# Expert layer with a transposed down projection and combine weights broadcast by DMA

## The diff under test

The down projection is computed transposed: slices of 128 columns of `dn` are stationary and `h` moves, 512 tokens at a time, so 12 matmuls a unit, and `out` has output columns on partitions. At the end ScalarE copies the four banks to `outT` in SBUF, TensorE turns them back with 16 transposes into the banks of `front` (which served as `up` and for the router), and VectorE adds from there. The biases are added in the same orientation.

The combine weights no longer pass through TensorE: `cwT` (64 experts x 1024 tokens) is stored once in DRAM (`cw_rows`), and for each expert unit SyncE loads two rows of it, each repeated over 64 partitions, into one of two `spread` buffers of 128 x 1024 floats. VectorE reads `spread` in place of `weight` and waits for its loading. `parts`, `cw_partsT` and `select` are gone with their transposes, copies and splits; the fp32 weights are turned behind unit 5, and the experts are taken in plain order of pairs. The core of the diff:

```diff
-    def turn_parts(pe):
-        pe.wait_ge(parts_done, 1)
-        pe.wait_ge(ready, 1)
-        for h in range(2):
-            for c in range(TC):
-                last = pe.transpose(banks.bitcast(BF16)[0:3 * HALF, h, c * P:(c + 1) * P],
-                                    parts[:, c, h, :, :].rearrange("p a e -> p (a e)"), g.ident16[:, :])
-            last.then_inc(parts_turned, 1)
-
     def turn_weights(pe):
+        pe.wait_ge(kept, 1)
         for c in range(TC):
-            if c % 4 == 0:
-                pe.wait_ge(r.parts_copied, c // 4 + 1)
             last = pe.transpose(banks[0:E1, c // 4, c % 4 * P:(c % 4 + 1) * P], exps[:, c, :], g.ident[:, :])
...
-    def copy_parts(act):
-        for h in range(2):
-            act.wait_ge(parts_turned, h + 1)
-            act.activation(r.cw_partsT[:, h, :], banks.bitcast(BF16)[0:3 * HALF, h, :], ACT.Copy).then_inc(r.parts_copied, 1)
-
     def copy_weights(act):
         act.wait_ge(cw_turned, 1)
+        act.wait_ge(ready, 1)
         act.activation(r.cwT[0:E1, :], banks[0:E1, :, :], ACT.Copy).then_inc(r.cw_copied, 1)
...
-    def split_parts(dve):
-        halves = exps[:, :, :].rearrange("p c (h e) -> p c h e", h=2)
-        rest = shifted[:, :, :].rearrange("p c (h e) -> p c h e", h=2)
-        own.link(dve.tensor_copy(parts[:, :, :, 0, :], halves))
-        own.link(dve.tensor_tensor(rest, halves, parts[:, :, :, 0, :], ALU.subtract))
-        own.link(dve.tensor_copy(parts[:, :, :, 1, :], rest))
-        dve.tensor_tensor(parts[:, :, :, 2, :], rest, parts[:, :, :, 1, :], ALU.subtract).then_inc(parts_done, 1)
+        own.link(dve.tensor_reduce(total[:, :], exps[:, :, :], X, ALU.add))
+        own.link(dve.reciprocal(total[:, :], total[:, :]))
+        dve.tensor_tensor(exps[:, :, :], exps[:, :, :], total[:, :].rearrange("p (c o) -> p c o", o=1).to_broadcast(wide), ALU.mult).then_inc(kept, 1)
...
-        weight = ctx.enter_context(nc.psum_tensor("weight_l1", [P, 2, 512], F32))
-        out = ctx.enter_context(nc.psum_tensor("out_l1", [P, TC // 2, 2, D], F32))
+        spread = two("spread", [P, T])
+        outT = sb("outT", [P, 2, KC, 512])
+        front = ctx.enter_context(nc.psum_tensor("front_l1", [P, 4, 512], F32))
+        up, routing = front[:, 0:2, :], front[:, 2:4, :]
+        out = ctx.enter_context(nc.psum_tensor("out_l1", [P, 2, KC, 512], F32))
...
+                def load_spread(m, pair, s):
+
+                    for j in range(2):
+                        sp.dma_start(spread[s][j * H1:(j + 1) * H1, :],
+                                     g.cw_rows[bass.ds(2 * pair + j, 1), :].to_broadcast([H1, T])).then_inc(spread_loaded[s], 16)
+
+                def load_unit(m, s):
+
+                    sp.wait_ge(up_lo_done, m - 1)
+                    load_up(m, s)
+                    sp.wait_ge(dn_lo_done, m - 1)
+                    load_dn(m, s)
+
+                for m in range(2, NS):
+                    load_unit(m, m % 2)
+                sp.wait_ge(router.cw_copied, 1)
+                sp.dma_start(g.cw_rows[:, :], router.cwT[0:E1, :]).then_inc(rows_stored, 16)
+                sp.wait_ge(rows_stored, 16)
+                for m in (NS, NS + 1):
+                    load_spread(m, m - NS, m % 2)
+                    load_unit(m, m % 2)
+                with sp.Fori(0, (N - NS - 2) // 2) as i:
                     for s in range(2):
-                        sp.wait_ge(up_lo_done, 2 * i + s + 1)
-                        load_up(2 * i + s + 2, s)
-                        sp.wait_ge(dn_lo_done, 2 * i + s + 1)
-                        load_dn(2 * i + s + 2, s)
+                        m = NS + 2 + 2 * i + s
+                        load_unit(m, s)
+                        sp.wait_ge(hidden_done, Q * (m - 1))
+                        load_spread(m, 2 + 2 * i + s, s)
...
-                            if pair is not None:
-                                pe.wait_ge(hidden_done, Q * n + q - 1)
-                                last = pe.matmul(weight[:, q, :], select[:, bass.ds(pair, 1), :].rearrange("p o m -> p (o m)"),
-                                                 router.cw_partsT[:, s, t], start=True, stop=True)
                             last.then_inc(up_done, 1)
                     if not first:
                         o = 1 - s
@@ -1578,27 +1574,42 @@
                         pe.wait_ge(dn_lo_done, n)
                         pe.wait_ge(h_hi_done, Q * n)
                         pe.wait_ge(h_lo_done, Q * n)
-                        for c in range(TC):
-                            t = slice(c * P, (c + 1) * P)
-                            last = mm3(pe, out[:, c // 2, c % 2, :], (h_hi[o][:, t], h_lo[o][:, t]),
-                                       (dn_hi[o][:, :], dn_lo[o][:, :]), isinstance(n, int) and n == 1 and c % 2 == 0, not has_up)
-                            if not has_up and c % 2 == 1:
-                                last.then_inc(bank_done, 1)
+                        for h in range(2):
+                            t = slice(h * 512, (h + 1) * 512)
+                            for dc in range(KC):
+                                f = slice(dc * P, (dc + 1) * P)
+                                last = mm3(pe, out[:, h, dc, :], (dn_hi[o][:, f], dn_lo[o][:, f]),
+                                           (h_hi[o][:, t], h_lo[o][:, t]), isinstance(n, int) and n == 1, not has_up)
+                                if not has_up:
+                                    last.then_inc(bank_done, 1)
...
-                    pe.wait_ge(b2_loaded, 32)
+                    pe.wait_ge(b2_loaded, 16)
                     pe.wait_ge(router.cw_copied, 1)
-                    for c in range(TC):
-                        pe.matmul(out[:, c // 2, c % 2, :], router.cwT[0:E1 + ES1, c * P:(c + 1) * P], b2[:, :],
-                                  start=False, stop=False, skip_group_check=True)
+                    for h in range(2):
+                        for dc in range(KC):
+                            pe.matmul(out[:, h, dc, :], b2[:, dc * P:(dc + 1) * P], router.cwT[0:E1 + ES1, h * 512:(h + 1) * 512],
+                                      start=False, stop=False, skip_group_check=True)
+
+                def return_output(pe):
+
+                    for h in range(2):
+                        pe.wait_ge(outT_done, KC * (h + 1))
+                        for c in range(4):
+                            for dc in range(KC):
+                                last = pe.transpose(front[:, 2 * h + c // 2, c % 2 * D + dc * P:c % 2 * D + (dc + 1) * P],
+                                                    outT[:, h, dc, c * P:(c + 1) * P], g.ident[:, :])
+                            if c % 2 == 1:
+                                last.then_inc(returned, 1)
...
-                periods(pe, period, {0: router.take_logits, 5: router.turn_parts, 6: router.turn_weights, 7: add_biases})
+                periods(pe, period, {0: router.take_logits, 5: router.turn_weights, 7: add_biases})
+                return_output(pe)
...
+                def copy_output(act):
+                    for h in range(2):
+                        for dc in range(KC):
+                            act.wait_ge(bank_done, KC * h + dc + 1)
+                            act.activation(outT[:, h, dc, :], out[:, h, dc, :], ACT.Copy).then_inc(outT_done, 1)
...
-                periods(act, period, {1: router.exponentials, 5: router.copy_parts, NS - 1: last_copies})
+                periods(act, period, {1: router.exponentials, 5: router.copy_weights, NS - 1: last_shared})
+                copy_output(act)
...
+                        dve.wait_ge(spread_loaded[s], 32 * (uses - NS // 2))
                         for q in range(Q):
                             dve.wait_ge(silu_done, Q * n + q + 1)
                             dve.wait_ge(h_hi_done, Q * n + q - 1)
                             dve.wait_ge(h_lo_done, Q * n + q - 1)
-                            dve.tensor_tensor(hidden[:, q, :], silu[:, q, :], weight[:, q, :], ALU.mult).then_inc(hidden_done, 1)
+                            dve.tensor_tensor(hidden[:, q, :], silu[:, q, :], spread[s][:, q * 512:(q + 1) * 512], ALU.mult).then_inc(hidden_done, 1)
...
-                periods(dve, period, {0: router.shift_logits, 2: router.find_largest, 3: router.keep_largest, 4: router.split_parts})
+                periods(dve, period, {0: router.shift_logits, 2: router.find_largest, 3: router.keep_largest})
                 for m in range(TC // 2):
-                    dve.wait_ge(bank_done, m + 1)
-                    dve.tensor_tensor(g.x[:, 2 * m:2 * m + 2, :], g.x[:, 2 * m:2 * m + 2, :], out[:, m, :, :], ALU.add).then_inc(added, 1)
+                    dve.wait_ge(returned, m + 1)
+                    dve.tensor_tensor(g.x[:, 2 * m:2 * m + 2, :], g.x[:, 2 * m:2 * m + 2, :],
+                                      front[:, m, :].rearrange("p (j e) -> p j e", j=2), ALU.add).then_inc(added, 1)
                     dve.wait_ge(added, m + 1)
```

(4 more changed lines are left out.)

53 lines of the change are left out of this document (20 added, 33 removed).

## The computation

```python
probs = softmax(xf @ router_w + router_b)
tw, ti = top_k(probs, 8)
tw = tw / sum(tw)
for e in range(64):                      # hidden width 64
    h = silu(xf @ W1[e] + B1[e]) @ W2[e] + B2[e]
    cw = sum(where(ti == e, tw, 0.0), axis=-1)
    acc = acc + cw[:, None] * h
shared = sum over 2 of silu(xf @ SW1 + SB1) @ SW2 + SB2    # hidden width 512
x = x + acc + shared
```

## The kernel as it stood

| | us |
|---|---|
| median of three runs | 1605.73 |
| lowest and highest | 1605.65 and 1606.43 |
| the profiled execution | 1603.94 |
| its span, first to last instruction | 1601.9 |
| granted TensorE clock over the span, share of full | 0.954 |
| DMA traffic over the span | 49 GB/s |

### One profiled run, no edit

How to read it: one execution, slowest core, us unless ns; L and a number is a source line. 1 busy time by engine, 2 the same in 40 slices (tenths; PEclk the granted TensorE clock), 3 DMA queues, 4 the chain that set the end, 5 groups by cost and what they waited for, 6 DMA issues and landing times. The chain is left out here.

```text
span 1601.9 us, 26336 instructions
## 1 busy us (share of the span) xinstructions
PE 1501.0 (94%) x9326; PEld 1219.9 (76%) x9326; DVE 921.9 (58%) x1695; ACT 704.6 (44%) x1099; POOL 276.4 (17%) x287
## 2 busy tenths in 40 slices
PE   5799999899999999999998899999899899998894
PEld 4444444588888888888887788888778788887884
DVE  6778886545555555455556544444466445546556
ACT  5266667234444344443432455555443434343432
POOL 2111100012212122221220222222200112211100
PEclk8899999699999999999998899999999799999997
DMA  7711210111111111111100211111011211101000
GB/s 230 226 31 32 60 30 3 54 40 39 53 45 39 59 39 56 42 39 59 39 27 14 70 41 43 43 46 39 17 53 53 73 40 39 56 29 40 1 1 27
DMA packets 44551, 78.82 MB, mean 49 GB/s; under 512 B 7535, under 2 KB 27509, under 8 KB 43605
## 3 DMA queue, kind: packets, MB, share of 16 engines
q1 hardware_dynamic: 44501, 78.14, 15.9%
HBM read 67.40 MB, written 10.49 MB: 49 GB/s over the span
## 5 line engine op out<-in xcount | busy, mean ns | idle before, releaser
L1238 DVE TENSOR_TENSOR hidden_l<-silu_l,up_l 128x512 f32<-128x512 f32 x176 | 121.1, 688 | 308.4 <-ACT silu_l L1178 308.4
L73 PE MATMUL out_l<-dn_hi_l,h_hi_l 128*128 128x256 f32 x1024 | 295.4, 288 | 0.7 <-POOL dn_lo_l L1665 0.7
L1178 ACT ACTIVATE silu_l<-gate_l 128x512 f32<-128x512 f32 x176 | 105.4, 599 | 427.5 <-PE up_l L75 427.5
L75 PE MATMUL out_l<-dn_hi_l,h_lo_l 128*128 128x256 f32 x1024 | 289.5, 283 | 0.0
L74 PE MATMUL out_l<-dn_lo_l,h_hi_l 128*128 128x256 f32 x1024 | 289.4, 283 | 0.0
L73 PEld LDWEIGHTS out_l<-dn_hi_l,h_hi_l 128*128 128x128 f32 x1024 | 196.3, 192 | 2.8 <-issue 0.8
L74 PEld LDWEIGHTS out_l<-dn_lo_l,h_hi_l 128*128 128x128 f32 x1024 | 196.0, 191 | 2.8
L75 PEld LDWEIGHTS out_l<-dn_hi_l,h_lo_l 128*128 128x128 f32 x1024 | 195.9, 191 | 0.0
L798 DVE TENSOR_REDUCE maxima<-a_scores 128x1 f32<-128x512 f32 x256 | 164.6, 686 | 42.1 <-PE a_scores L736 41.6
L1210 POOL TENSOR_TENSOR gu_lo_l<-gu_raw_l,gu_hi_l 128x1024 fp32r<-128x1024 f32 x42 | 100.9, 2402 | 409.5 <-ACT gu_hi_l L1170 409.5
L1262 DVE SCALAR_TENSOR_TENSOR x_sb<-out_l,cw,x_sb 128x256 f32<-128x256 f32 x352 | 150.0, 478 | 30.5 <-PE out_l L75 24.8
(11 more groups left out here) (366 smaller groups left out, 2813.4 us busy)
## 6 DMA issues: line engine op xcount, KB each, us to landing
gu_raw_l<-w_units SPq DMA_DIRECT2D x44, 512.0 KB, 4.0
dn_raw_l<-w_units SPq DMA_DIRECT2D x44, 256.0 KB, 2.7
k_stack<-k_stacks SPq DMA_DIRECT2D x8, 768.0 KB, 5.8
up_raw_l<-w SPq DMA_DIRECT2D x40, 128.5 KB, 2.1
dn_raw_l<-w SPq DMA_DIRECT2D x40, 128.0 KB, 2.1
phi_a<-fside SPq DMA_DIRECT2D x8, 512.0 KB, 3.2
k_stacks<-kq_parts SPq DMA_DIRECT2D x8, 384.0 KB, 2.6
q_stack<-q_stacks SPq DMA_DIRECT2D x8, 384.0 KB, 6.3
```

Of the source, the lines that this page charges most:

```text
L73: pe.matmul(out, lhs[0], rhs[0], start=start, stop=False, skip_group_check=True)
L75: return pe.matmul(out, lhs[1], rhs[0], start=False, stop=stop, skip_group_check=True)
L1178: act.activation(silu[:, q % 2, :], gate[:, q % 2, :], ACT.Silu).then_inc(silu_done, 1)
L1238: dve.tensor_tensor(hidden[:, q % 2, :], silu[:, q % 2, :], up[:, q % 2, :], ALU.mult).then_inc(hidden_done, 1)
```

## Measured

Change in run time: -1.2%.

| | kernel before | changed kernel |
|---|---|---|
| median of the timed runs | 1605.88 us (1605.65 to 1606.43, 4 runs) | 1586.38 us (1585.52 to 1588.84, 4 runs) |
| ratio, 95% interval | | 0.9881 (0.9863 to 0.9898) |
| profiled run, its span | 1603.94, 1601.9 us | 1585.52, 1583.6 us |
| granted clock, mean | | 0.953 |

A forecast was written before the change was run, and what follows sets the result against it. TensorE's full matmul stream was taken to bound the expert loop. Terms -14.9 - 3.1 - 0.9 - 0.4 + 2.6 = -16.7 us took 1603.94 to 1587.2; 1.79 up to the median gave 1589.0 us, range 1585 to 1595.

The forecast's parts named there:

- part 3: Router's second half: 16 `turn_parts` transposes gone, -0.9 us; TensorE's wait for `cwT` before the biases gone, -0.4; bias passes 0.
- the tail: Stage end: copies and transposes delay VectorE's first add from 0.99 to near 3.5 us, +2.6 us, fully exposed.
- The `weight_l` matmuls: Expert loop on TensorE: 64 matmuls of 0.233 us leave the stream, -14.9 us.
- The transposed down projection: Down projection: 12 matmuls of 512 columns replace 24 of 256, -3.1 us over 39 units, ends 0 and -4.
- The new DMAs: SP's queue in the expert loop: two 256 KB broadcasts per unit land in 3.2 to 4.5 us, covered, 0.
- rival A: Expert loop: slow broadcast paces the stage, +24 us, 1630, at an 8.7 us landing; 7%, gain mostly eaten 3%.
- The chain behind the stream: Between up and down projections: silu, hidden and splitting still fit a 5.58 us unit, 2.6 us of slack staying.
- Rival D: Expert loop: silu, hidden and splitting become the pace, near 1604 us; 1%.
- Rival B: Behind the stage: a new stretch of half clock takes back 4.8 us, 1594, or 1597 with low down gain; 13%.
- Rival C: Behind the stage: one stretch of half clock goes away, 1584 us; 4%.

The follow-up runs named there:

- e1: Changed kernel keeping the DMA broadcast, with the down projection, its tail and the biases as before the change: 1586.58 us, ratio 0.9888.
- e3: Changed kernel with h moving 256 tokens at a time in the down projection, 24 matmuls, dn still stationary: 1594.04 us, ratio 0.9932.
- e4: Changed kernel with one spread buffer instead of two, so each load waits for the unit before: 1645.17 us, ratio 1.0254.
- e5: Changed kernel with every broadcast made twice, first into a scratch buffer nobody reads: 1608.35 us, ratio 1.0025.
- e6: Changed kernel without the copies and transposes at the end, transposed sums added to x as they lie: 1587.34 us, ratio 0.9899.
- a0: The changed kernel unaltered, run again beside its two halves on one chip: 1589.95 us, ratio 0.9904.
- a1: The changed kernel unaltered, run a third time on the chip of the last experiments: 1587.81 us, ratio 0.9896.
- e2: Kernel before with only the transposed down projection, its biases and turning back; combine weights still through TensorE: 1604.72 us, ratio 1.0003.

## Looking back

### Why the prediction was right

The stage came out at -17.5 us where the sum said -16.7, and 1586.4 us against 1589.0. Of these 2.6 us, 0.8 lie in the stage: 0.3 in the down pitch, 0.3 in the biases, 0.1 in the rest of part 3 and 0.1 in the tail. Another 0.9 are the span's difference outside the stage, and 0.9 come from the step from the profiled execution to the median, put at 1.79 us and 0.86 for the changed kernel. The last two are scatter, not mechanism.

1. *The `weight_l` matmuls, -14.9.* Right. e1 isolates them: its loop is 14.48 us shorter in 31 units, 0.467 a unit, as read from the earlier trace rows. It also settles that the work comes out of the stream in full: no engine took their place.

2. *The transposed down projection, -3.1.* The pitch is 0.231 us, slightly under the 0.2325 of the up matmuls. From 2.87 to 2.77 are 0.10 a unit or 3.9 us over 39 units by that row; by the loops of e1 and of the changed kernel it is 0.086, or 3.4. Both lie within the ends of 0 and -4. The trace decides against the estimate of -1.2 us by the Trainium skill's "TensorE: Matmul & The Clock Gate", "Back-to-back issue gap": with those gaps the two forms would be nearly alike, and e3 shows that they are not. The prediction did not say which of width and orientation saves; e3 does.

3. *The router's second half and the biases, -0.9 and -0.4.* Right, with one term missed. From the first down projection to unit 8 the trace went from 42.42 to 40.07 us, and it can be split, with these rows beside the earlier trace rows:

```profile
930.21 1.04 PE L1398 MATMUL front_l<-ident_sb,exps 128*64 128x128 f32 x8
...
942.22 3.60 PE L1594 MATMUL out_l<-cwT,b_l 66*128 66x512 f32 x8
945.25 0.80 PE L73 MATMUL front_l<-xnT_hi_n,up_hi_l 128*128 128x512 f32 x1
```

The transposes of `turn_parts` were 0.96 us and the wait for `cwT` 0.42. The biases, put at 0, take 945.25 - 942.22 = 3.03 us instead of 3.34, which is -0.31. The seven shared units in this part gain 0.66 by their down pitch.

4. *The new DMAs, 0.* Right in the result, with several numbers off. One transfer lands in 3.7 us (median, 3.4 to 5.0; 3.9 in the other two traces), and the pair, from its first issue on, in 4.7 to 4.9 (4.5 to 5.6), above the 3.2 to 4.5 assumed. An issue takes 0.47 to 0.60 us, not 0.33, and the second goes some 0.7 us behind the first. In the unit above it goes at 1042.77, 5.6 us behind the `hidden` at 1037.20 (5.5 in the median), not 5.0. `up_raw` is issued 1.6 us later behind `dn_raw` than before, not 0.7, and lands in 3.3 us, not 2.1. Neither was late: that second transfer has landed at 1046.50, 1.8 us ahead of the `hidden` at 1048.34 that needs it, and it is at least 1.1 us ahead in every unit of the three traces. e4 and e5 show what would have followed: rival A was a real mechanism, a single buffer turns the gain into a loss of 2.5%, and a doubled traffic takes the gain away. The Trainium skill's "SBUF — State Buffer", "Door 1" (partitions 0 to 63 reach half of the ports), gave an estimate of 4.4 us for the pair; measured are 4.7 to 4.9. That agrees in size; it does not show the mechanism, since no run loaded all 128 partitions at once.

5. *The chain behind the stream.* Right: TensorE is busy for 174.2 of 175 us. In the unit above `h_lo` ends at 1046.10 and its down matmuls start at 1048.66, 2.56 us of slack where 2.6 was forecast. Rival D did not show.

6. *The tail, +2.6.* Right: 3.48 us to the first add where 3.5 was forecast, +2.51 in the tail, and e6 gives 2.50 back.

*Rival B, the clock,* was right as a mechanism and wrong as to its trigger. It was thought to be set off by what the change moves. But the changed kernel's three traces have the same stage to 0.05 us and 448.1, 451.5 and 451.5 us behind it. Stretches that come or go by themselves moved the whole time by 3.5 us. The profiled run of the first comparison is without them, and the gain came out at 19.5 us (1605.88 to 1586.38); in the other two it was 14.3 and 15.5. The stage's 17.5 lie between. The runs of a0 and a1 fall apart accordingly: at a mean granted clock of 0.955 or 0.956 they took 1585.4 to 1586.1 us, at 0.952 or less 1589.5 to 1591.8. The kernel before has one trace but 37 runs beside the experiments, and they scatter in the same way: 1602.4 to 1604.6 us at 0.954 or 0.955, 1604.5 to 1607.4 at 0.952 or 0.951. Its four runs of the first comparison, 1605.65 to 1606.43, lie in the upper part of that spread, above the later medians of 1603.35 to 1604.29. So of the 19.5 us some 2 are luck in the runs (or the chip) of the kernel before, which the forecast's starting point of 1605.73 shares, and 1.4 to 3.6 are luck in those of the changed kernel. The four runs of the first comparison's changed kernel, 1585.5 to 1588.8 us at 0.953 to 0.955, do not sort so clearly by their clock. What brings such a stretch on stays open. *Rival C,* the opposite case, is the same scatter seen from the other end.

What the prediction did not ask is how the gain is shared. From the first down projection on, the broadcast alone carries 16.4 of 17.5 us (e1). The transposition saves 3 us in the loop and 0.8 ahead of it and costs 2.5 in the tail, which leaves 1.5 us alone (e2) and 1.1 on top of the broadcast.

### What to carry to other kernels

Where TensorE is the stream that everything follows, matmuls that only replicate a row over partitions can be handed to a DMA whose landing fits two buffers; work out the cycle (delay of the issue plus landing of the last transfer, plus the step from there to its reader, halved) and count the issues of the queue too, at what a broadcast's issue takes. An operand layout that widens the moving side pays in every matmul, and its turning back is paid once, so count both before choosing. When a step is brought forward, ask what the engine behind it will start sooner, and judge a part of a kernel by its own stretch of the trace where the rest scatters by more than it can bring.
